# Layer one's experts of a two-layer decoder: late routing, the first expert by halves, and early splits

### What does this kernel compute?

```python
x = x + _L1_xattn_ref(_layernorm(x), ctx_1024, ...)       # 8 heads of 64
x = x + _L1_ffn_ref(_layernorm(x), router_w, router_b, ...)

def _L1_ffn_ref(x, ...):                                  # E = 8 experts, K = 2, cap = 33
    logits = jnp.einsum('btc,ce->bte', x, router_w) + router_b
    # of each token the best two experts; in each expert the token takes the next slot
    # of its sequence (33 slots for each expert and sequence, later ones are dropped)
    probs, pos, idx, einp = jax.vmap(...)(x, logits)
    einp2 = jnp.swapaxes(einp, 0, 1).reshape(E, Bb * cap, Cc)          # 8 x 528 x 256
    h = jnp.einsum('eti,eih->eth', einp2, w_c_fc) + b_c_fc             # 1024 hidden
    g = jnp.einsum('eti,eih->eth', einp2, w_gate) + b_gate
    o = jnp.einsum('eth,eho->eto', jax.nn.silu(h * g), w_c_proj) + b_c_proj
    # each token: its two outputs, weighted by the softmax of its two best logits
```

### Which lines change?

The attention's loop ends one iteration after the last sequence; iteration B holds only the slots of sequence B - 3 and the last result. The routing that is left of the last two sequences, B - 2 and B - 1, is done in the experts' block, among the products of expert 0. That expert is done in 16 half steps: 8 pieces for the columns of sequences 0 to 7, then the same 8 for sequences 8 to 15. In the last attention iterations ScalarE rounds pieces 0 to 3 of expert 0 and GpSimd splits them, into memory that the attention's own weight and context parts share. The hidden values' high part is now a second Silu of ScalarE, in place of a cast of VectorE, for all experts. The exponential of the weights is a power on GpSimd. The odd experts' gate and proj weights take the memory of the attention's weights.

```diff
@@ context_attention_1
-            for i in range(-3, B + 4):
+            for i in range(-3, B + 1):
                 iteration(i, i % 2)
...
+        def split_piece(pool, j):
+            pool.wait_ge(e1.piece_rounded, j + 1)
+            for low, high, whole in zip(e1.part(e1.w_low, j), e1.part(e1.w_high, j), e1.piece(e1.even, j)):
+                last = nc.gpsimd.tensor_tensor(low, whole, high.bitcast(F32), ALU.subtract)
+            last.then_inc(e1.piece_split, 1)
...
             def iteration(i, par):                     # GpSimd
+                if i == B:
+                    split_piece(pool, 2)
+                    split_piece(pool, 3)
+                    return
                 if within(i - 1):
                     norm_power(nc, sh, pool, ln, i)
                 split_context(0, i, par)
                 add_bias(i)
+                if i == B - 1:
+                    split_piece(pool, 0)
+                    split_piece(pool, 1)
...
                 evacuate("slots1", i, par)             # ScalarE
+                if i == B - 1:
+                    act.wait_ge(e1.w_in[0], 48)
+                    round_piece(0)
+                    round_piece(1)
                 exps(i, 1, 0)
...
                 copy_probs(i, 1, 3)
+                if i == B - 1:
+                    round_piece(2)
+                    round_piece(3)
...
@@ experts_1, GpSimd
+                norm_power(nc, sh, pool, ln, 1)
+                dispatch.keep_low(pool, LAST, 1)
+                dispatch.keep_best(pool, LAST - 1, 0)
+                split_piece(0, 4)
+                dispatch.one_hot(pool, LAST - 1, None)
+                split_piece(0, 5)
+                dispatch.keep_best(pool, LAST, 1)
+                split_piece(0, 6)
+                dispatch.one_hot(pool, LAST, (slots_mm, 2))
+                split_piece(0, 7)
...
@@ experts_1, ScalarE
-                        nc.scalar.activation(hid[:, j % 2, :, :], ubuf[:, j % 2, :, :], ACT.Silu).then_inc(hid_done, 1)
+                        nc.scalar.activation(hid[:, j % 2, :, :], ubuf[:, j % 2, :, :], ACT.Silu)
+                        act.wait_ge(piece_used, at)
+                        act.sem_inc(passed, 1)
+                        nc.scalar.activation(hid_high[:, :, :], ubuf[:, j % 2, :, :], ACT.Silu).then_inc(hid_done, 1)
...
+                def half_step(s, j, half):
+                    u = j % 2
+                    act.wait_ge(g_mm, s + 1)
+                    nc.scalar.activation(gbuf[:, u, :], ps[:, 2 + u, 0:HALF], ACT.Identity, bias=sh.columns[:, 64 + j:65 + j]).then_inc(g_taken, 1)
+                    if s < NJ - AHEAD:
+                        round_piece(0, s + AHEAD)
+                    act.wait_ge(u_ready, s + 2)
+                    nc.scalar.activation(hid[:, u, half, :], ubuf[:, u, half, :], ACT.Silu)
+                    if s >= 2:
+                        act.wait_ge(piece_used, s - 1)
+                    nc.scalar.activation(hid_high[:, u, :], ubuf[:, u, half, :], ACT.Silu).then_inc(hid_done, 1)
+                    if half == 1 and j >= 2:
+                        round_piece(0, j + AHEAD)
+                    if s == 3:
+                        take_slots(LAST - 1, 0)
+                    if s == NJ - 1:
+                        take_slots(LAST, 1)
+                        act.wait_ge(slots_taken, 4)
+                        round_inputs(1)
...
@@ experts_1, VectorE
+                def half_step(s, j, half):
+                    half_input(s, j, half)
+                    if s == 0:
+                        dve.wait_ge(rows_mm, 1)
+                        nc.vector.tensor_copy(dispatch.own[:, :, :], rows_bank.rearrange("p (c t) -> p c t", c=2)).then_inc(own_ready, 1)
+                        take_ranks(LAST - 1, 0)
+                    else:
+                        half_low(s - 1)
+                    if s == 1:
+                        dve.wait_ge(logits_mm, 1)
+                        dispatch.take_logits(logits_bank).then_inc(logits_taken, 1)
+                        dispatch.take_best(dve, LAST, 1, (logits_taken, 1))
+                    if s == 2:
+                        dispatch.mark_experts(dve, LAST)
+                    if s == 5:
+                        take_ranks(LAST, 1)
+                    if s == NJ - 1:
+                        split_half(1)
...
@@ experts_1, TensorE
+                def half_step(s, j, half):
+                    if j == 0:
+                        pe.wait_ge(ex_split, half + 1)
+                    hidden_half(s, j, half)
+                    if s == 0:
+                        dispatch.rank_products(pe, ranks_banks[0], LAST - 1).then_inc(ranks_mm, 1)
+                        pe.wait_ge(xn_ready, 1)
+                        for c in range(2):
+                            last = nc.tensor.transpose(rows_bank[:, c * T:(c + 1) * T], dispatch.xn[:, c * 128:(c + 1) * 128],
+                                                       sh.c("ident")[:T, :T])
+                        last.then_inc(rows_mm, 1)
+                    if s == 1:
+                        pe.wait_ge(own_ready, 1)
+                        pe.wait_ge(ranks_taken, 1)
+                        dispatch.logits(pe, logits_bank).then_inc(logits_mm, 1)
+                    if s >= 2 and s != NJ:
+                        out_half(s - 2)
+                    if s == 3:
+                        slot_products(LAST - 1, 0)
+                    if s == 4:
+                        pe.wait_ge(slots_taken, 2)
+                        dispatch.rank_products(pe, ranks_banks[1], LAST).then_inc(ranks_mm, 1)
+                    if s == NJ - 1:
+                        out_half(s - 1)
+                        slot_products(LAST, 1)
...
```

More of the change, by code:

```diff
@@ L2290, in iteration, with round_piece @@
                 copy_probs(i, 1, 3)
+                if i == B - 1:
+                    round_piece(2)
+                    round_piece(3)
                 evacuate("value2", i, par)
+            def round_piece(j):
+                for high, whole in zip(e1.part(e1.w_high, j), e1.piece(e1.even, j)):
+                    last = nc.scalar.copy(high, whole)
+                last.then_inc(e1.piece_rounded, 1)
             act.wait_ge(sh.w_loaded["c1"], 64)
@@ L2656, in of_piece, with opening @@
             def of_piece(u, j):
-                m = slice(j * 128, (j + 1) * 128)
-                return weights[u].gate[:, :, m], weights[u].fc[:, :, m], weights[u].proj[:, j, :].rearrange("p (c n) -> p c n", c=2)
+                return w.piece(weights[u], j)
             def parts_of(split, j):
-                return [split[:, j, k, :].rearrange("p (c n) -> p c n", c=2) for k in range(3)]
+                return w.part(split, j)
+            def opening(eng, step):
+                for half in range(2):
+                    for j in range(NJ):
+                        step(half * NJ + j, j, half)
@@ L2664, in _, with split_piece @@
             @block.gpsimd
             def _(pool):
-                with pool.Fori(0, E1 - 1, 2) as e2:
-                    for n in range(2 * NJ):
[L2668 to L2672, removed]
+                def split_piece(e2, n):
+                    j = n % NJ
+                    pool.wait_ge(piece_rounded, e2 * NJ + n + 1)
+                    for low, high, whole in zip(parts_of(w_low, j), parts_of(w_high, j), of_piece(n // NJ, j)):
+                        last = nc.gpsimd.tensor_tensor(low, whole, high.bitcast(F32), ALU.subtract)
+                    last.then_inc(piece_split, 1)
@@ L2674, in _ @@
+                pool.wait_ge(euler_set, 1)
+                pool.wait_ge(diff_ready, 1)
+                nc.gpsimd.tensor_tensor(prob[:, 1, :], euler[:, :].broadcast_to([T, B]), diff[:, :], ALU.pow).then_inc(ediff_ready, 1)
+                for n in range(NJ, 2 * NJ):
+                    split_piece(0, n)
+                with pool.Fori(2, E1 - 1, 2) as e2:
+                    for n in range(2 * NJ):
+                        split_piece(e2, n)
             @block.scalar
@@ new lines, in round_inputs, with take_slots @@
+                def round_inputs(half):
+                    nc.scalar.copy(ex_high[:, 0, :, halves[half]], ex[:, :, 0, halves[half]]).then_inc(ex_rounded, 1)
+                def take_slots(q, nth):
+                    for k in range(2):
+                        act.wait_ge(slots_mm, nth * 2 + k + 1)
+                        dispatch.take_slots(slot_banks[k], q, k).then_inc(slots_taken, 1)
+                def half_step(s, j, half):
[17 more added lines that the diff above has]
+                        round_inputs(1)
@@ L2699, in _ @@
                 act.sem_inc(g_taken, 1)
-                for n in range(AHEAD):
+                round_inputs(0)
+                for n in range(EARLY, AHEAD):
                     round_piece(0, n)
-                act.wait_ge(diff_ready, 1)
-                nc.scalar.activation(prob[:, 1, :], diff[:, :], ACT.Exp).then_inc(ediff_ready, 1)
+                opening(act, half_step)
                 pairs(act, pair)
```

(76 more changed lines are left out.)

107 lines of the change are left out of this document (68 added, 39 removed).

### Where does the old version spend its time?

One profiled execution on the slowest core, in us unless ns is written; L12 is line 12 of the kernel. 1 busy time (PEld: TensorE's weight loads), 2 busy tenths in 40 slices (PEclk: granted clock), 3 DMA queues, 4 the chain that ended last, 5 costly groups with the idle time before them and its releaser, 6 DMA issues. The chain is left out here.

```text
span 1851.1 us, 36828 instructions
## 1 busy us (share of the span) xinstructions
PE 1644.8 (89%) x12703; PEld 1358.4 (73%) x12703; DVE 1167.7 (63%) x2713; ACT 845.5 (46%) x2455; POOL 575.1 (31%) x894
## 2 busy tenths in 40 slices
PE   6997599999998785899999579999999759999988
PEld 3665377777776574788888557777777659999986
DVE  5776467777776543477776546666666446666656
ACT  2333256555554142455555434444444235544524
POOL 2112223444442253222210022232322155444413
PEclk9999699999998898999999789999999969999999
DMA  8000323444450452000000030000000031123001
GB/s 249 0 0 1 124 69 123 129 128 127 128 153 12 154 171 94 21 14 14 16 6 1 1 110 18 18 18 18 18 9 1 1 137 69 69 91 114 1 1 40
DMA packets 87274, 114.25 MB, mean 62 GB/s; under 512 B 4788, under 2 KB 76680, under 8 KB 86888
## 3 DMA queue, kind: packets, MB, share of 16 engines
q1 hardware_dynamic: 82008, 99.56, 16.8%
q0 software_dynamic: 5136, 12.98, 2.1%
HBM read 64.68 MB, written 47.84 MB: 61 GB/s over the span
## 5 line engine op out<-in xcount | busy, mean ns | idle before, releaser
L1312 PE MATMUL ps<-e_ex_high,e_w_high 128*128 128x264 f32 x512 | 146.8, 287 | 6.4 <-POOL e_w_low L2671 6.4
L1312 PE MATMUL ps<-e_ex_high,e_w_low 128*128 128x264 f32 x512 | 146.6, 286 | 0.0
L1312 PE MATMUL ps<-e_ex_low,e_w_high 128*128 128x264 f32 x512 | 146.2, 285 | 0.0
L1027 ACT ACTIVATE c_probs<-ps,c_negmax 112x375 f32<-112x375 f32 x256 | 143.5, 581 | 2.1 <-DVE c_negmax L1126 2.1
L1224 PEld LDWEIGHTS ps<-const,c_probs 112*125 112x125 f32 x768 | 97.7, 193 | 47.8 <-DVE c_pT L1142 27.5
L1126 DVE TENSOR_REDUCE c_negmax<-ps 112x2 f32<-112x750 f32 x128 | 114.2, 934 | 25.5 <-PE ps L1255 25.5
L1224 PE MATMUL ps<-const,c_probs 112*125 112x112 f32 x768 | 115.8, 288 | 3.6 <-ACT c_probs L1027 2.4
L1924 PE MATMUL ps<-xnT,s_qkv 128*128 128x224 f32 x512 | 110.5, 365 | 4.7 <-ACT e_gate_up L1717 4.2
L1733 ACT ACTIVATE s_probs<-ps,s_negmax 112x112 f32<-112x112 f32 x256 | 86.5, 364 | 36.7 <-DVE s_negmax L1791 36.7
L1312 PEld LDWEIGHTS ps<-e_ex_high,e_w_high 128*128 128x128 f32 x512 | 97.7, 191 | 6.6 <-issue 6.6
L1924 PEld LDWEIGHTS ps<-xnT,s_qkv 128*128 128x128 f32 x512 | 94.8, 193 | 10.5 <-ACT e_gate_up L1717 5.8
(11 more groups left out here) (392 smaller groups left out, 4741.7 us busy)
## 6 DMA issues: line engine op xcount, KB each, us to landing
expert_rows<-d_zero SPq DMA_DIRECT2D x16, 2240.0 KB
c_ctx_in<-in_ctx SPq DMA_DIRECT2D x32, 375.0 KB
e_x_in<-expert_rows SPq DMA_DIRECT2D x43, 128.0 KB, 2.2
expert_rows<-e_y POOLq DMA_DIRECT2D x43, 128.0 KB, 2.1
e_w_gate_even<-in_L_ffn_w_gate SPq DMA_DIRECT2D x4, 1024.0 KB, 5.1
e_w_fc_even<-in_L_ffn_w_c_fc SPq DMA_DIRECT2D x4, 1024.0 KB, 7.3
e_w_proj_even<-in_L_ffn_w_c_proj SPq DMA_DIRECT2D x4, 1024.0 KB, 9.7
e_w_gate_odd<-in_L_ffn_w_gate SPq DMA_DIRECT2D x4, 1024.0 KB, 5.0
```

Of the source, the lines that this page charges most:

```text
L1027: last = nc.scalar.activation(probs[:, g % 2, r, :], ps[:T, r, 0:S], ACT.Exp, bias=negmax[:, par, h:h + 1], accum_out=sums[:, par, h:h + 1])
L1312: last = nc.tensor.matmul(out, a, b, start=start and n == 0, stop=stop and n == len(pairs) - 1)
```

### How long did it take before?

| | |
|---|---|
| median of 3 runs | 1855.84 us (1847.66 to 1855.99) |
| profiled execution | 1852.79 us, span 1851.1 us |
| TensorE (PE) busy | 1644.8 us, 89% of the span |
| VectorE (DVE) busy | 1167.7 us, 63% |
| ScalarE (ACT) busy | 845.5 us, 46% |
| GpSimd (POOL) busy | 575.1 us, 31% |
| mean granted TensorE clock | 0.948 |

### Did it help?

Run time went down by 0.61%.

The change took the median from 1856.47 us to 1845.06 us in 20 runs each; the ratio is 0.9939, with a 95% interval of 0.9927 to 0.9951. That is 11.4 us less.

The account below looks back on a forecast made before the run. The prediction took the expert stage as bound by TensorE (1286 matmuls in 160 us, 98% busy). Its terms, 16 - 2 - 2.5 - 3 + 1.5 = 10 us gained, gave 1846 us, between 1838 and 1853.

Parts of the forecast that it names:

- The handover: Between attention and experts: first expert product about 16 us earlier, to 1483; attention delayed by about 2 us.
- The opening: Expert 0's start: routing's own products about 2.5 us, a stop of about 3 us, 1.5 us back.
- the old ramp: Start of expert 0 before the change: cost 10 us; half steps and low clock should cost about as much again.
- The stops of the new opening: Expert 0, between the halves: about 3 us while the last slots are copied, rounded and split.
- The early splits: Pieces 0 to 3 split already: two us gained; rounding two pieces on ScalarE delays the attention about 2 us.
- The second Silu in place of VectorE's cast: Expert stage: VectorE loses a cast a piece, ScalarE gains a Silu, both off the path.
- The steady part: Expert stage on TensorE: stays as it was, since nothing lowers the count of 1286 matmuls.
- The other side that was named: Sixteen half steps wait on ScalarE-VectorE chain, over 1 us more each; stays about 1855 us; within 0.5% had 0.37.

### Why was the prediction right, and where its sum was not?

The prediction was 1846 us, and 1845.06 was measured. The main cause is the one it named: the last two sequences' routing no longer stands alone between the attention and the experts. Counted from the first load of the cross-attention's block, the first expert product starts at 420.6 us instead of 436.0, 15.4 us earlier, and putting the routing back into the attention's tail moved it back to 436.2. With the routing put back, no gain was left by the ratio to the kernel before (1.0003, 0.9979 to 1.0028). That one move costs expert 0 part of it again, and it pays only together with two others of the change, the early splits and the second Silu: with either undone, most of the gain was gone.

That the sum came out so near is in part luck. It missed a stop of 7 us that the old kernel had and the new one lost, and it took the cost of the new opening too small by about as much.

- **The handover.** Predicted: the first expert product 16 us earlier, less 2 for an attention that ends later, 14 net. Measured: 15.4 net. The attention's last result products ended 3.8 us later; without the early rounding and splits 2.1 later, so that these cost 1.7 of it, near the 2 predicted. The gap behind them shrank from 24.6 to 5.4 us, counted from their start to the first expert product.
- **The opening.** Predicted: the routing's own products 2.5 us and one stop of 3 us, less 1.5 us, in all 4 us given back. Measured: expert 0 takes 55.8 us instead of 51.0, 4.9 more. The net figure holds, its terms do not. Of the 10 us that the old ramp cost, about 7 were one stop of VectorE: a cast of 7.62 us, where the same cast takes 0.44 us otherwise, while GpSimd split pieces without a pause. With these splits paced, and nothing else changed, the old expert 0 took 43.4 us by its trace (the ratio of the times was 0.9979, 0.9955 to 1.0003). Against that, the new opening costs 12.4 us more, not 4. The step that failed is the ramp: it was taken whole as a cost that half steps and the low clock would bring "about as much again".
- **The stops of the new opening.** Predicted: one of about 3 us, between the halves. Measured: 3.73 us ahead of that, for the split of piece 7, which stood behind the last sequence's one-hot in GpSimd's order; 1.92 us between the halves; and 1.99 us near the end for VectorE. With the split of piece 7 moved ahead of that one-hot the first of them was gone: expert 0 took 51.5 us, 4.4 us less, and all parts together 3.2 us less by the trace. The ratio to the kernel before (0.9938) did not differ from that of the change (0.9939).
- **The early splits.** Predicted: 2 us gained and 2 us lost. Measured: without them the kernel took 7.6 us more by its trace, nearly all in expert 0 (62.5 us instead of 55.8). The step that failed is that only the first piece was counted. The half steps ask for a piece about every 2.2 us by the prediction's own figures (18 products at 0.12 us), and GpSimd's three instructions of 0.7 us for a piece, with the routing's beside them, leave it nothing to spare. Where the splits had not been done early, TensorE stood 2.21 us for a one-hot that GpSimd did behind them; an estimated 4 us more came from some 40 more products at the lower clock.
- **The second Silu in place of VectorE's cast.** Predicted: off the path. On the kernel before it is nearly so: alone it changed the time by a ratio of 0.9997 (0.9972 to 1.0022, so that up to 5.2 us are not excluded), with 2.2 us less in experts 1 to 6 by the trace. In the new opening it is not: with the cast put back the kernel took 1854.28 us, no gain left (ratio 1.0000, 0.9976 to 1.0023), and expert 0 took 63.2 us. A half step gives VectorE half the columns at a time and the same number of instructions for each; in a stretch of its second half VectorE was busy for 12.92 of 15 us, an estimated 4 of them because its operations are held up by GpSimd's splits (a cast takes 0.43 to 1.62 us instead of 0.29, a subtraction up to 0.88 instead of 0.43). Of the 7.3 us in expert 0, TensorE's longer waits make 2.7 and the lower clock an estimated 4 (71 products 0.22 us apart instead of 30).
- **The steady part.** Predicted unchanged. Experts 1 to 6 took 213.2 us instead of 214.9, 1.7 us less; every kernel of the study with the second Silu has 212.7 to 213.2, every one with the cast 214.8 to 215.4.

The other side that was named was half steps that wait for their chain until nothing is left. The kernels without the second Silu or without the early splits came near to it in time, though more by a few stops and the lower clock than by sixteen short waits. The prediction gave it no condition, and so did not see that these two parts, which it counted at nothing, keep it away.

The Trainium skill, in "SBUF — State Buffer", section "Who interferes with whom", says that VectorE shares one pair of ports with GpSimd and that whoever has them makes the other wait; it names copies in the two-port modes and operations with two inputs in SBUF. The traces agree in kind: a cast (7.62 us) and, when it was gone, a subtraction of two SBUF tiles (7.41 us) were held, while the operation ahead of them, which reads PSUM, took 0.77 us beside the same splits. They differ in length: the page has the loser wait for one instruction, here it waited through some ten of GpSimd's of 0.7 us each, until about the end of the run. The measurement decides.

What stays open is why VectorE did not get in between two of those instructions. In the new kernels it mostly does: without the early splits GpSimd works without a pause from 1491.16 to 1506.57 us, and no operation of VectorE on 264 columns takes over 1.01 us there. But the width alone does not decide it, as shorter holds stand in the new kernels too. In the same trace a cast of two columns took 1.88 us, through the end of a run of three splits; it took 0.17 us in the kernel after, where GpSimd stood still. With piece 7 split first, a subtraction of 264 columns took 2.18 us. What ends such a hold, no run here tells. VectorE, then GpSimd, without the early splits, and VectorE's cast in the kernel after:

```profile
1487.40 1.88 DVE L2053 CAST d_chosen<-d_best_at 112x2 f32<-112x2 uint32 x1
```

```profile
1487.17 0.72 POOL L2701 TENSOR_TENSOR c_kv_low<-e_w_gate_even,c_kv_high 128x256 fp32r<-128x256 f32 x1
1487.86 0.72 POOL L2701 TENSOR_TENSOR c_kv_low<-e_w_fc_even,c_kv_high 128x256 fp32r<-128x256 f32 x1
1488.54 0.72 POOL L2701 TENSOR_TENSOR c_kv_low<-e_w_proj_even,c_kv_high 128x256 fp32r<-128x256 f32 x1
```

```profile
1492.21 0.17 DVE L2053 CAST d_chosen<-d_best_at 112x2 f32<-112x2 uint32 x1
```

Three parts of the change were not undone by themselves: the half steps, the power on GpSimd in place of the exponential, and the shared memory of the odd experts' weights. With the routing back in the attention's tail, the half-step opening took 47.9 us, the whole-step one with paced splits 43.4 us, which suggests that the half steps are no gain by themselves, though these two kernels differ in more than that; whether the late routing could do without them is open.

### What carries over to other kernels?

When serial work is moved beside the next stage, ask of every helper engine whether it can keep the finer pace there: here the move gave 15.4 us at the first product, and two side measures that look like nothing by themselves, work done early on GpSimd and a cast moved from VectorE to ScalarE, decide over 7.6 and 10.8 us by the traces; these amounts overlap and do not add up. In a start-up ramp, look at the duration of each single instruction before it is put down to the clock or the pipeline: one instruction at seventeen times its usual time was a hold by another engine here, and a pause in that engine's run ended it. In an in-order queue, put work whose inputs are there ahead of work that waits.

### What did the runs show of the hardware?

- A cast of VectorE from SBUF to SBUF (otherwise 0.44 us) took 7.62 us, and a subtraction of two SBUF tiles (otherwise 0.71 us) 7.41 us, while GpSimd ran tensor operations back to back; they ended 0.3 and 0.57 us after GpSimd's last. With pauses put between GpSimd's pieces the same cast took 0.44 us.
- Shorter holds came at smaller widths: 1.62 us for a cast of 264 columns (otherwise 0.29), 2.18 us for a subtraction of 264 columns (otherwise 0.42), 1.88 us for a cast of two columns (otherwise 0.17).
- The hold reached TensorE (a wait of 7.02 us), and its products behind the wait came 0.22 us apart for some 3 us, the lower of the two clocks (1.2 GHz), and 0.12 us apart after that (2.4 GHz).
